# LayerNorm statistics: the odd chunks of the bf16 copy move from ScalarE to VectorE

### What does this kernel compute?

```python
def _layernorm(x, axis=-1, eps=1e-5):
    m = jnp.mean(x, axis=axis, keepdims=True)
    v = jnp.var(x, axis=axis, keepdims=True)
    return (x - m) / jnp.sqrt(v + eps)
...
# _L0_ffn_ref
        xr = mu_r * x + (1.0 - mu_r) * x_prev
        xk = mu_k * x + (1.0 - mu_k) * x_prev
        r = jax.nn.sigmoid(jnp.einsum('btc,dc->btd', xr, W_r))
        k = jnp.einsum('btc,dc->btd', xk, W_k)
        k_act = jnp.square(jax.nn.relu(k))
        out = r * jnp.einsum('btc,dc->btd', k_act, W_v)
...
# _L0_attn_ref
    x = _layernorm(hidden_states, ln1_g, ln1_b)
    ...          # low-rank Q, K, V, causal softmax attention, low-rank output
    h = hidden_states + attn_out
    x2 = _layernorm(h, ln2_g, ln2_b)
    hmid = jax.nn.gelu(x2 @ fc1_U @ fc1_V + fc1_b, approximate=True)
    return h + hmid @ fc2_U @ fc2_V + fc2_b
...
    x = x + 0.5 * _L0_ffn_ref(_layernorm(x, axis=-1), ...)
    x = x + _L0_attn_ref(_layernorm(x, axis=-1), ...)
    x = x + 0.5 * _L0_ffn_ref(_layernorm(x, axis=-1), ...)
```

### Which lines change?

In `emit_ln` the copy of the even chunks stays on ScalarE; that of the odd chunks becomes a `tensor_copy` on VectorE, emitted at the same place, so ahead of the pass's squares in VectorE's order. The sum over a chunk waits for the engine that copied it. All four LayerNorms use this function.

```diff
-                    cm = p.s(lambda e, c=c, half=half, X=X, scratch=scratch: e.activation(
-                        scratch[:, TH * c:TH * (c + 1)],
-                        X[:, T * c + TH * half: T * c + TH * half + TH],
-                        AF.Identity), wait=w, inc=True)
+                    if c % 2 == 0:
+                        cm = ("S", p.s(lambda e, c=c, half=half, X=X, scratch=scratch:
+                                       e.activation(
+                            scratch[:, TH * c:TH * (c + 1)],
+                            X[:, T * c + TH * half: T * c + TH * half + TH],
+                            AF.Identity), wait=w, inc=True))
+                    else:
+                        cm = ("V", p.v(lambda e, c=c, half=half, X=X, scratch=scratch:
+                                       e.tensor_copy(
+                            scratch[:, TH * c:TH * (c + 1)],
+                            X[:, T * c + TH * half: T * c + TH * half + TH]),
+                            wait=w, inc=True))
                     cast_marks.append(cm)
...
-                            wait=[("S", cast_marks[c])] +
+                            wait=[cast_marks[c]] +
```

### What does the profiler show before the change?

How to read it: one execution, slowest core, us unless ns; L and a number is a source line. 1 busy time by engine, 2 the same in 40 slices (tenths; PEclk the granted TensorE clock), 3 DMA queues, 4 the chain that set the end, 5 groups by cost and what they waited for, 6 DMA issues and landing times. The chain is left out here.

```text
span 2634.6 us, 26590 instructions; the slowest of 8 cores (2622.3 to 2634.6 us)
## 1 busy us (share of the span) xinstructions
PE 1594.0 (61%) x5849; PEld 567.9 (22%) x5960; DVE 1005.1 (38%) x1656; ACT 778.5 (30%) x950; POOL 12.0 (0%) x26
## 2 busy tenths in 40 slices
PE   1446685126768677777676595266666665327665
PEld 0012231002222222222221241012222221003332
DVE  0486734763343443443432034301020000566761
ACT  1212223021445445445444313112221211302221
POOL 0000000000000000000000000000000000000000
PEclk9578896558777777778777796589999998658888
DMA  9000003302000000000021200810000001700003
GB/s 222 11 0 1 1 1 128 127 0 48 4 16 14 4 16 4 15 16 3 4 82 52 49 1 0 137 23 1 1 1 1 0 1 51 173 0 1 1 1 128
DMA packets 7739, 88.11 MB, mean 33 GB/s; under 512 B 1201, under 2 KB 3378, under 8 KB 4658
## 3 DMA queue, kind: packets, MB, share of 16 engines
q0 software_dynamic: 3168, 33.84, 7.5%
q1 hardware_dynamic: 4434, 52.56, 5.6%
HBM read 92.97 MB, written 25.17 MB: 45 GB/s over the span
## 5 line engine op out<-in xcount | busy, mean ns | idle before, releaser
L901 ACT ACTIVATE AT<-sd 128x1024 bf16<-128x1024 f32 x320 | 327.4, 1023 | 304.3 <-PE sd L890 287.7
L938 PE MATMUL pb<-AT,VA 128*65 128x512 bf16 x640 | 229.1, 464 | 122.6 <-DVE QB L845 48.1
L1198 PE MATMUL pq<-HMt,f2U 128*128 128x512 bf16 x503 | 155.2, 384 | 173.7 <-ACT HMt L1191 145.6
L733 PE MATMUL pb<-x,Wu 128*128 128x512 bf16 x735 | 203.3, 422 | 65.3 <-DMA Wu<-Upm 59.3
L1226 DVE SCALAR_TENSOR_TENSOR H<-pq,csts,H 128x512 f32<-128x512 f32 x32 | 24.0, 751 | 482.9 <-PE pq L1218 480.5
L1191 ACT ACTIVATE HMt<-pq,csts 128x512 bf16<-128x512 f32 x128 | 87.9, 687 | 368.9 <-PE pq L1182 368.9
L890 PE MATMUL sd<-QB,KB 64*128 64x512 bf16 x640 | 136.0, 458 | 51.3 <-ACT AT L901 49.5
L743 DVE CAST Pq<-pb 128x512 bf16<-128x512 f32 x96 | 66.4, 692 | 227.5 <-PE pb L733 224.8
L912 DVE TENSOR_TENSOR AT<-AT,bcst 128x512 bf16<-128x512 bf16 x256 | 108.9, 426 | 113.1 <-ACT AT L901 88.6
L1182 PE MATMUL pq<-P1t,f1V 128*128 128x512 bf16 x501 | 133.6, 387 | 8.4 <-ACT P1t L1164 3.8
L938 PEld LDWEIGHTS pb<-AT,VA 128*65 128x65 bf16 x640 | 69.8, 122 | 262.4 <-issue 246.4
(11 more groups left out here) (158 smaller groups left out, 1858.6 us busy)
## 6 DMA issues: line engine op xcount, KB each, us to landing
S<-x_in SPq DMA_DIRECT2D x2, 4096.0 KB, 40.6
spill_h<-H SPq DMA_DIRECT2D x2, 4096.0 KB, 12.4
H<-spill_h SPq DMA_DIRECT2D x2, 4096.0 KB, 21.7
S<-spill_s SPq DMA_DIRECT2D x2, 4096.0 KB, 20.6
x_out<-S SPq DMA_DIRECT2D x2, 4096.0 KB, 17.7
Wu<-Upm POOLq DMA_DIRECT2D x8, 768.0 KB, 8.3
wkS<-wkT POOLq DMA_DIRECT2D x2, 2048.0 KB, 23.2
wvS<-wvT POOLq DMA_DIRECT2D x2, 2048.0 KB, 38.9
```

The lines of the kernel that those rows point to most:

```text
L733: p.t(lambda e, tile=tile, m=m, pi=pi, tt=tt, c=c, woff=woff: e.matmul(tile[:, :], Wu[:, woff + 1024 * pi + 128 * c:woff + 1024 * pi + 128 ...
L901: sm = p.s(lambda e, s=s, i0=i0, pp=pp: e.activation(ATb[:, TQ * (4 * s + 2 * pp):TQ * (4 * s + 2 * pp) + 2 * TQ], SD[s][:, :], AF.Exp, sc ...
L938: p.t(lambda e, i=i, h=h, tC=tC, slot=slot, is_last=is_last: e.matmul(tC[0:DH + 1, :], VA[:, VAW * i + 65 * h:VAW * i + 65 * h + 65], ATb[ ...
L1198: p.t(lambda e, tileA=tileA, ic=ic, p2=p2, hslot=hslot: e.matmul(tileA[:, :], f2U[:, 512 * ic + 128 * p2:512 * ic + 128 * (p2 + 1)], HMt[: ...
```

### What were the times without the change?

| | before |
|---|---|
| time, median of 2 runs | 2632.95 us (2630.95 to 2634.97) |
| the profiled execution: its time | 2636.15 us |
| its span, on the slowest core (core 6) | 2634.6 us |
| spans of the 8 cores | 2622.3 to 2634.6 us |
| granted TensorE clock, mean of a core | 0.786 to 0.795 |
| busy PE / DVE / ACT, core 6 | 61% / 38% / 30% |
| line 322 on ACT, 128x1024 bf16<-f32 | 64 instructions, 1057 ns each in the median |

### What was expected?

The prediction took TensorE's sums, slow at first, as the new limit of each LayerNorm pass, ending near 13 us instead of 14.8. About 2 us in each of eight passes, 16 us in all, gave 2617 us, range 2602 to 2632.

### Faster or slower?

Faster: a run takes 0.82% less time than it did.

The changed kernel takes 2610.66 us in the median, the kernel before 2632.98 us in the same measurement: 22.3 us less. The ratio is 0.9918 with a 95% interval of 0.9897 to 0.9939. In the profiled executions the slowest core's span went from 2634.6 to 2608.0 us, and the mean of the eight cores' spans from 2628.9 to 2600.6 us. All ratios leave out the runs that a slower state of the chip had disturbed; the medians do not.

A forecast was written before the change was run, and what follows sets the result against it.

The forecast's parts named there:

- The main cause: LayerNorm pass: eight ScalarE copies in a row, 9.09 us, hold back the sums of squares; moving four takes about 4.5 us off ScalarE.
- The saving per pass: LayerNorm passes: about 2 us saved in each of eight, 16 us in all.
- the new limit: LayerNorm pass after the change: TensorE's sums end near 13 us, later than VectorE's squares at about 10.5 us.
- its slow pace: TensorE's sums in a pass: pairs 0.85 us apart at first, 0.52 us later.
- The 10 us: LayerNorm pass: TensorE's faster pace was assumed to come some 10 us after the first copy.
- the optimistic case: LayerNorm pass, TensorE fast early: VectorE's squares set the end at about 11 us, saving 3.7 us a pass, 30 us in all.
- the prediction's picture: End of a LayerNorm pass: TensorE, slow at first, ends it near 13 us, after VectorE's squares at about 10.5 us.
- The estimate of a copy on VectorE: One moved chunk copy: 0.7 us, like a bf16 square, to 1.2 us, half of a float32 add.
- The first pass of the first LayerNorm: Claimed to gain less than the others: it waits for its second transfer until 55.73.
- VectorE's copies of the second transfer's chunks: First pass of the first LayerNorm: four squares held behind copies of chunks 5 and 7, feared to cost 1 to 3 us.

### Why was the prediction right, and which term was too small?

**The direction and the range were right.** 2617 us was forecast, in 2602 to 2632; 2610.66 us was measured, against 2632.98 us before. The main cause is the one that was named: with all copies on ScalarE a LayerNorm pass waited for eight copies in a row (9.09 us) before the sums of squares could start, 9.9 to 10.0 us after the first copy; with every second copy on VectorE, ScalarE's four take 4.50 us, and the sums of squares start 6.7 to 7.6 us after its first copy (means of all cores, the very first pass left out). The eight passes together became 24.7 us shorter. The mean span of the eight cores fell by 28.3 us, and the median time of the runs by 22.3 us. With only two of the eight copies moved the second passes of the LayerNorms, from ScalarE's first copy to the first short row, stood in between: 12.63 us, against 14.90 before and 11.63 with four.

**The saving per pass was the mis-sized term.** The prediction put about 2 us on each pass, 16 us in all; behind the first pass of all it was 2.7 to 3.5 us. It took TensorE as the new limit, and let its slow pace (0.85 us for a chunk's two sums) last until some 10 us after the first copy, as in the trace before, so that a pass would end near 13 us. Counted in the same way, from ScalarE's first copy, the passes ended after 11.3 to 12.3 us in the means, because the slow pace ended sooner. In the kernel before, core 6 (start and end of the stretch, its length, busy time and instructions of PE, PEld, DVE, ACT and POOL, then the granted clock, DMA share and GB/s):

```profile
403.00:407.60 4.60, 4.05 (x9) 0.71 (x9) 2.77 (x4) 3.40 (x4) 0.00 (x0) 0.50 1.23 413
407.60:409.30 1.70, 1.70 (x6) 0.34 (x4) 0.69 (x1) 0.00 (x0) 0.00 (x0) 0.67 0.36 116
409.30:412.40 3.10, 3.06 (x12) 0.87 (x11) 0.00 (x0) 0.00 (x0) 0.00 (x0) 1.00 0.95 344
```

and after the change, core 3, the first two stretches in a first pass, the other two in a second pass:

```profile
397.50:402.30 4.80, 4.79 (x12) 1.11 (x13) 3.51 (x6) 3.02 (x3) 0.00 (x0) 0.53 0.77 273
402.30:407.80 5.50, 5.46 (x21) 1.50 (x19) 2.58 (x4) 0.00 (x0) 0.00 (x0) 1.00 1.15 381
419.80:422.60 2.80, 2.79 (x7) 0.59 (x7) 2.39 (x5) 2.62 (x3) 0.00 (x0) 0.52 0.00 0
422.60:429.60 7.00, 6.89 (x26) 1.98 (x25) 5.49 (x8) 0.41 (x1) 0.00 (x0) 1.00 0.00 0
```

In this pass before the change the clock stood at half (1.2 of 2.4 GHz) until some time between 407.6 and 409.3, 10 us or more after the first copy at 397.58; after the change it rose some 6 us after ScalarE's first copy (396.20) in the first pass and some 4 us after it (418.51) in the second. On all cores, in the 56 passes behind the first one of each core, it rose 4.0 to 7.4 us after ScalarE's first copy with the change. Before, it did so after 4.5 to 6.9 us in 14 of the 56, and after 10.4 to 13.5 us in the other 42. The 10 us were thus no constant of the pass even before the change. The sums now follow each other with almost no gap, which fits the earlier rise, but no run isolates why it comes early in every pass.

Nearly all sums of squares then ran at the full clock: the stretch from their start to the first short row is 4.54 us at best; in the mean of the second passes it was 4.94 us before and is 4.59 us now. The Trainium skill's page "TensorE: Matmul & The Clock Gate", section "Wait — 56ns, not 53.3ns?", gives 426.7 ns from start to start for back-to-back matmuls of 512 columns at 1.2 GHz and 215.7 ns at 2.4 GHz. The traces agree at half the clock, with 0.85 us for two at a granted 0.50, and come near it at 1.00, where 50 extra sums put ahead of a pass took 10.95 us (0.219 us each); two sums of squares took 0.525 us there.

**The clock is not where most of the gain came from.** With TensorE kept at the full clock through the second passes, and all eight copies left on ScalarE, a pass took 14.29 us, 0.6 us less than before. The untouched kernel says the same, for first passes too: the 14 passes in which the clock rose early still took 14.2 to 14.4 us from ScalarE's first copy. In one of them, on core 3, the first pass of the second LayerNorm, the sums of squares ran at their best pace and still had to wait for the copies; TensorE, at a granted 1.00, is busy for 2.25 of the 3.90 us ahead of them.

```profile
397.34 9.10 ACT L322 ACTIVATE scr<-S 128x1024 bf16<-128x1024 f32 x8
...
407.04 4.39 PE L354 MATMUL pp<-scr,bcst 128*1 128x512 bf16 x16
...
411.61 0.68 DVE L367 TENSOR_SCALAR statA<-pp 1x512 f32<-1x512 f32 x1 [3.56 <-PE pp L354]
```

```profile
403.10:407.00 3.90, 2.25 (x8) 0.63 (x8) 2.77 (x4) 3.15 (x3) 0.00 (x0) 1.00 1.42 487
407.00:411.60 4.60, 4.43 (x17) 1.27 (x16) 0.69 (x1) 0.00 (x0) 0.00 (x0) 1.00 0.80 271
```

That is 14.27 us, with 9.7 us up to the sums of squares. At the full clock in both kernels the copies are worth 14.29 - 11.25 = 3.0 us per second pass; the other 0.2 us of the 3.3 us is the clock that rose sooner (it cost 14.90 - 14.29 = 0.6 us before and 11.63 - 11.25 = 0.4 us now).

**In second passes VectorE's queue is the floor, and TensorE's slow pace is what lies above it.** The prediction held VectorE's end, about 11 us, for the optimistic case. It is the floor: with the full clock through the second passes of the changed kernel each took 11.24 or 11.25 us, set by four copies and eight squares in VectorE's order (0.795 us each) and 0.93 us behind them. Without that help, 15 of the changed kernel's 32 second passes end so, 0.93 to 0.99 us behind VectorE's last square. In the other 17 it is TensorE that ends them, up to 1.1 us later, as in the prediction's picture. On core 0, in the second LayerNorm, where the clock rose late:

```profile
415.44 4.50 ACT L324 ACTIVATE scr<-S 128x1024 bf16<-128x1024 f32 x4
...
419.49 6.27 DVE L352 TENSOR_TENSOR scr<-scr 128x1024 bf16<-128x1024 bf16 x8
...
427.83 0.68 DVE L375 TENSOR_SCALAR statA<-pp 1x512 f32<-1x512 f32 x1 [2.07 <-PE pp L362]
```

With all eight copies on VectorE the floor rose to 14.5 us, a table load of 1.28 us came between the short rows of each LayerNorm, and most of the kernel's gain was gone (a ratio of 0.9991 to the kernel before, interval 0.9953 to 1.003). In first passes the prediction's picture of the limit holds: TensorE starts at half the clock, the sums of squares follow without a wait for VectorE, whose squares end some 9 us after ScalarE's first copy, and the passes behind the first LayerNorm's end 11.6 to 12.3 us after that copy in the means.

**The smaller points.** The estimate of a copy on VectorE, 0.7 to 1.2 us, held at its lower end (0.694 us). The first pass of the first LayerNorm gained less than the others, as forecast: 1.9 us, of which 1.6 us lie behind the arrival of its second transfer. Its first four squares now stand behind VectorE's copies of the second transfer's chunks, which the prediction feared would cost 1 to 3 us; on core 3 all eight ended before TensorE's last sums, so that this did not come. A term was left out: in three LayerNorms ScalarE's table load (1.28 us) stood alone at the head of the first pass, and VectorE now copies during it. TensorE doesn't start sooner by it, since it starts with chunk 0, which ScalarE still copies; but VectorE's squares end sooner, 9 us after ScalarE's first copy instead of 10.3 us in second passes.

### What carries over to other kernels?

Where one engine feeds a chain with equal pieces in a row and another engine idles, splitting the pieces is worth the time by which the next step starts sooner, up to the second engine's own queue: add up what that engine has to do in the stretch before deciding how many pieces it gets. Here, in second passes, four of eight was worth 3.3 us, two 2.3 us, and all eight 0.3 us. When the pace of a step depends on the clock that it is granted, don't carry the length of its slow phase over from one pass of one trace: in the kernel before it ended anywhere from 4.5 to 13.5 us after the first copy. Bound the gain by the step at either pace.

### What did the runs show of the hardware that was not expected?

- A busy TensorE ahead of a pass was of little use when it then rested. After 36 sums at a granted 1.00 it rested 4.2 to 4.7 us in most second passes; on core 0, in the second LayerNorm, the clock was 0.75 in the mean of that stretch and 0.50 in the 9 us behind it. In six of the 32 second passes of the kernel before with these sums the clock was still at 1.00 after such a rest, and fell during the pass. With 50 sums and a rest of 1.2 to 1.6 us it stayed at 1.00 in all second passes of both kernels (in the kernel before with two extra sums behind each of the first seven chunks).
- The rise of the clock within one kernel differs from pass to pass and core to core. In the kernel before, with the same copies at the same spacing, it came 4.5 to 6.9 us after the first copy in 14 passes and 10.4 to 13.5 us after it in 42.
- Operations that follow each other on one engine, each behind the end of the one before, cost more than their duration: ScalarE's copies of 1.057 us come every (9.09 - 1.057) / 7 = 1.148 us, VectorE's of 0.694 us every (3.08 - 0.694) / 3 = 0.795 us.
- Taking an engine's work away moved its table load, but not off the chain. With no copies on ScalarE the load of 1.28 us went from the head of the LayerNorm, where the first copy waited for it, to between its short rows, where VectorE waited for it.
